# Softmax denominators of two attentions inverted token-major, with a new order of steps

### Which function is being tuned?

```python
xn = layernorm(x)
x = x + attn0(xn) + block0(xn)     # causal attention; block0 = causal attention + 8 experts, top 2
xn = layernorm(x)
x = x + attn1(xn) + moe1(xn)       # full attention; 8 experts, top 2

# each attention, per head
p = exp(q @ k.T * scale - rowmax)
heads = (p @ v) / p.sum(-1)        # the denominators that the change concerns
out = concat(heads) @ w_out
```

### What was edited?

The denominators are first brought to a token-major layout: for each tile of 128 tokens, "heads_sum" multiplies the sums by 8 columns of the identity, which leaves a PSUM tile of 128 tokens by 8 heads. VectorE inverts this (32 elements per partition for four token tiles, 16 for two) and copies each inverse to 16 neighbouring columns. "heads_spread" then turns each 128x128 tile back by a product with the identity, and VectorE multiplies the result with the sums. The constant matrix `spread` is no longer made on GpSimd. The order of all steps (`SCORE`), the zero products (`WARM`) and their number at the start (`EARLY`) are new too.

```diff
-EARLY = 11
+EARLY = 15
+PAIR_HEADS = P // VALUE_ROWS
 WARM = {
-    ('max', 0, 2, 0, 1, 0): 7, ('max', 0, 1, 1, 2, 1): 5, ('expert_out', 0, 1, 0, 0): 1, ('turn', 0, 'y'): 17,
-    ('max', 0, 0, 3, 1, 0): 2, ('max', 0, 1, 2, 0, 0): 2
+    ('max', 0, 1, 0, 0, 0): 3, ('max', 0, 1, 0, 2, 1): 2, ('max', 0, 1, 0, 3, 1): 1, ('max_turn', 0, 1, 0): 3,
...
+    ('scores', 0, 2, 1, 3, 0): 2, ('expert_out', 0, 1, 1, 0): 2
 }
-    constants = [("masks", 0), ("bias_parts", 0), ("spread", 0)]
+    constants = [("masks", 0), ("bias_parts", 0)]
-        by_tensor = [("heads_spread", b, u, pair) for pair in range(QUADS // 2)]
+        by_tensor = [(kind, b, u, pair) for pair in range(QUADS // 2) for kind in ("heads_sum", "heads_spread")]
 SCORE = """
-AAAAA1CCBLA5A2M2AM5ABKKKAKNCAM2M4A3M4M2A6BA0M2T5M0M2AAM5M2D1M5S0S2M5M0S2AM4T6S0M2M4NVCKM2S0VM4WKM2S4M0S4T6M2M0VM4M2S
...
+AAAAA4A5BCCA3KM5AAAM2KKM5AM2M4CA0M2D1A6T4M5M3M0KCS5M3M5S0M3A2M0M5AS3VAM3S0AT2M5S0KM2M5S0D4S0M2KVNM5S0VM2VS0M4T6S2M0S
...
 # VectorE
+                elif kind == "heads_sum":
+                    u, pair = step[2:]
+                    sums = bank(step)[:, 0:query_tiles(u) * PAIR_HEADS].rearrange("p (t h) -> p t h", h=PAIR_HEADS)
+                    eng.reciprocal(sum_inv[:, pair, 0:query_tiles(u), :], sums).then_inc(vector_done.sem, 1)
+                    order.work_freed[step] = vector_done.count()
+                    eng.wait_ge(vector_done.sem, order.work_freed[step])
+                    wide = heads_inv[:, 0:query_tiles(u) * P].rearrange("p (h r) -> p h r", r=VALUE_ROWS)
+                    narrow = sum_inv[:, pair, 0:query_tiles(u), :].rearrange("p t h -> p (t h)")
+                    eng.tensor_copy(wide, narrow.unsqueeze(2).to_broadcast([P, query_tiles(u) * PAIR_HEADS, VALUE_ROWS]))\
+                       .then_inc(vector_done.sem, 1)
+                    order.dve[step] = vector_done.count()
                 elif kind == "heads_spread":
...
-                    eng.reciprocal(heads_inv[:, some], bank(step)[:, some]).then_inc(vector_done.sem, 1)
...
-                    eng.tensor_tensor(heads_of[pair][:, some], head_sums[:, q % 2, some], heads_inv[:, some], ALU.mult)\
+                    eng.tensor_tensor(heads_of[pair][:, some], bank(step)[:, some], head_sums[:, q % 2, some], ALU.mult)\
                        .then_inc(vector_done.sem, 1)
 # TensorE
-                elif kind == "heads_spread":
+                elif kind == "heads_sum":
                     u, side = step[2:]
                     eng.wait_ge(scalar_done.sem, order.act["values", b, u, 2 * side + 1, TILES - 1])
-                    eng.wait_ge(spread_made.sem, 1)
                     q = order.head_pairs.index(step[1:])
-                    some = slice(0, query_tiles(u) * P)
-                    columns(bank(step)[:, some], spread[:, :], head_sums[:, q % 2, some]).then_inc(work_full.sem, 1)
+                    dst = bank(step)
+                    for t in range(query_tiles(u)):
+                        ins = columns(dst[:, t * PAIR_HEADS:(t + 1) * PAIR_HEADS], head_sums[:, q % 2, t * P:(t + 1) * P],
+                                      ident[:, SUM_COL:P:VALUE_ROWS])
+                    ins.then_inc(work_full.sem, 1)
+                    work_full.count()
+                elif kind == "heads_spread":
+                    u, side = step[2:]
+                    eng.wait_ge(vector_done.sem, order.dve["heads_sum", b, u, side])
+                    dst = bank(step)
+                    for t in range(query_tiles(u)):
+                        some = slice(t * P, (t + 1) * P)
+                        ins = columns(dst[:, some], heads_inv[:, some], ident[:, :])
+                    ins.then_inc(work_full.sem, 1)
                     work_full.count()
```

More of the change, by code:

```diff
@@ L70 @@
 WARM = {
-    ('max', 0, 2, 0, 1, 0): 7, ('max', 0, 1, 1, 2, 1): 5, ('expert_out', 0, 1, 0, 0): 1, ('turn', 0, 'y'): 17,
-    ('max', 0, 0, 3, 1, 0): 2, ('max', 0, 1, 2, 0, 0): 2
+    ('max', 0, 1, 0, 0, 0): 3, ('max', 0, 1, 0, 2, 1): 2, ('max', 0, 1, 0, 3, 1): 1, ('max_turn', 0, 1, 0): 3,
+    ('max', 0, 1, 1, 0, 0): 2, ('max', 0, 1, 1, 2, 0): 1, ('max', 0, 1, 1, 3, 0): 3,
+    ('scores', 0, 1, 0, 1, 0): 1, ('max_turn', 0, 1, 1): 1, ('max', 0, 1, 2, 3, 0): 1,
+    ('max', 0, 1, 2, 3, 1): 1, ('scores', 0, 1, 1, 1, 1): 1, ('scores', 0, 1, 2, 0, 0): 1,
+    ('scores', 0, 1, 2, 1, 1): 1, ('turn', 0, 'y'): 18, ('expert_in', 0, 1, 0, 0): 1, ('max', 0, 2, 0, 1, 1): 2,
+    ('expert_in', 0, 1, 1, 0): 1, ('max', 0, 2, 1, 0, 0): 2, ('max', 0, 2, 1, 0, 1): 5,
+    ('expert_out', 0, 1, 0, 0): 2, ('scores', 0, 2, 0, 0, 0): 2, ('values', 0, 2, 0, 0): 1,
+    ('max', 0, 2, 2, 0, 1): 4, ('values', 0, 2, 0, 1): 2, ('values', 0, 2, 0, 3): 2,
+    ('scores', 0, 2, 1, 3, 0): 2, ('expert_out', 0, 1, 1, 0): 2
 }
@@ L126 @@
 SCORE = """
-AAAAA1CCBLA5A2M2AM5ABKKKAKNCAM2M4A3M4M2A6BA0M2T5M0M2AAM5M2D1M5S0S2M5M0S2AM4T6S0M2M4NVCKM2S0VM4WKM2S4M0S4T6M2M0VM4M2S
[L128 to L131, removed]
+AAAAA4A5BCCA3KM5AAAM2KKM5AM2M4CA0M2D1A6T4M5M3M0KCS5M3M5S0M3A2M0M5AS3VAM3S0AT2M5S0KM2M5S0D4S0M2KVNM5S0VM2VS0M4T6S2M0S
+4M2VM4LM0S2S5M2VBT4M5S0M2VVS5M0S2WM5M0S3M5VT2LS3M0VM3WS0M5VS2M0H4S5VS0M2S4H6S2S0M4VS2M5S0VNVVT5S2M0S5H4VS0M2S5H4M0S5
+H3S5S0T4LVFVVS3M5S0VS2S5FS0VF4VLVM2S5S0F4VE5M0VE2E5M0LM2WFFVO4O5T6HS0E2E4WWE0O2VO3S1S5O4S2S0WE5E2E0O4VF2S4O3VO2VWS4R
+3E1WE5E3HHE0E5HHE2E0O6VO3KO2O0HO2O4O6H5O3FFF2F0I2F4D6G5FI0FM2FKM5GM0M3YI5GKI0T4M5M0J2S3M5M0J2S3VM5S0M2VT1J4S5M2VM0VM
+4S2J6S0M2T4VS0M5S2M0J4VS5S0J2VT4VS2S5G0VVG2S0VS3VS1S5H0VJ3VVVH6H4J1H6GH5
 """
@@ L193, in __init__ @@
         singles = {"turn", "project", "max_turn", "out_project", "route", "route_turn",
-                   "route_bias", "heads_spread"}
+                   "route_bias", "heads_sum", "heads_spread"}
         self.work, self.pair = {}, {}
@@ L329, in build @@
         heads_raw = sb("heads_raw", [P, TILES * P])
-        spread = sb("spread", [P, P])
+        sum_inv = sb("sum_inv", [P, 2, TILES, PAIR_HEADS])
         heads_den = sb("heads_den", [P, HALF])
@@ L394, in build @@
         bias_landed = signal("bias_landed", 16)
-        spread_made = signal("spread_made")
         keys_cleared = signal("keys_cleared")
@@ L666, in _ @@
                     some = slice(0, query_tiles(u) * P)
-                    if pair:
-                        eng.wait_ge(vector_done.sem, order.dve["heads_spread", b, u, 0])
-                    eng.reciprocal(heads_inv[:, some], bank(step)[:, some]).then_inc(vector_done.sem, 1)
-                    order.work_freed[step] = vector_done.count()
-                    eng.wait_ge(vector_done.sem, order.work_freed[step])
-                    eng.tensor_tensor(heads_of[pair][:, some], head_sums[:, q % 2, some], heads_inv[:, some], ALU.mult)\
+                    eng.tensor_tensor(heads_of[pair][:, some], bank(step)[:, some], head_sums[:, q % 2, some], ALU.mult)\
                        .then_inc(vector_done.sem, 1)
-                    order.dve[step] = vector_done.count()
+                    order.work_freed[step] = order.dve[step] = vector_done.count()
                 elif kind == "out_project":
@@ L1139, in _ @@
                         closed_sum.append(step)
+                elif kind == "heads_sum":
+                    u, side = step[2:]
+                    eng.wait_ge(scalar_done.sem, order.act["values", b, u, 2 * side + 1, TILES - 1])
+                    q = order.head_pairs.index(step[1:])
+                    dst = bank(step)
[4 more added lines that the diff above has]
+                    work_full.count()
                 elif kind == "heads_spread":
                     u, side = step[2:]
-                    eng.wait_ge(scalar_done.sem, order.act["values", b, u, 2 * side + 1, TILES - 1])
-                    eng.wait_ge(spread_made.sem, 1)
-                    q = order.head_pairs.index(step[1:])
-                    some = slice(0, query_tiles(u) * P)
-                    columns(bank(step)[:, some], spread[:, :], head_sums[:, q % 2, some]).then_inc(work_full.sem, 1)
+                    eng.wait_ge(vector_done.sem, order.dve["heads_sum", b, u, side])
[4 more added lines that the diff above has]
+                    ins.then_inc(work_full.sem, 1)
                     work_full.count()
@@ L1341, in _ @@
                     bias_split.count()
[L1342 to L1347, removed]
                 elif kind == "route_turn":
```

### What did one profiled run look like?

The page is one execution under the profiler, slowest core; times in us unless marked ns, Lnnn a source line. Parts: engine busy times, 40 slices in busy tenths (PEclk is TensorE's granted clock), DMA queues, the critical chain, the costliest instruction groups (busy, mean ns, idle before and its releaser), DMA issues.

```text
span 206.7 us, 6606 instructions; the slowest of 8 cores (201.6 to 206.7 us)
## 1 busy us (share of the span) xinstructions
PE 178.5 (86%) x2807; PEld 101.1 (49%) x2807; DVE 132.8 (64%) x260; ACT 117.1 (57%) x149; POOL 67.2 (33%) x151
## 2 busy tenths in 40 slices
PE   7586886889999997999999999977998599879991
PEld 2133343343434252588786668765873333333360
DVE  3479798998999987706602202222255898998554
ACT  5944346846796877584597786220400805557950
POOL 5677204944455566112146221000001034410200
PEclk9979999999999998899999999997899999999999
DMA  3779450410064535000001001350000340000000
GB/s 78 212 248 238 116 156 5 132 36 10 0 132 117 177 71 141 0 3 3 3 0 41 3 0 39 75 204 6 0 3 3 103 127 5 6 10 11 6 5 25
DMA packets 11214, 13.18 MB, mean 64 GB/s; under 512 B 3496, under 2 KB 9440, under 8 KB 11120
## 3 DMA queue, kind: packets, MB, share of 16 engines
q1 hardware_dynamic: 10032, 11.84, 21.2%
q10 hardware_dynamic: 1152, 0.92, 1.8%
HBM read 6.93 MB, written 0.16 MB: 34 GB/s over the span
## 4 chain that ended last, share of the span: by engine, by line
PE 55%; DVE 30%; issue 7%; ACT 2%; POOL 2%; DMA 2%; SPq 0%; DVEq 0%; ACTq 0%
PE psum L988 22%; DVE neg_max L632 18%; PE psum L1130 8%; PE psum L993 5%; PE psum L1109 4%; PE psum L995 4%; PE psum L1079 4%; PE psum L994 4%; PE psum L1002 2%; ACT probs L918 2%; DMA x_in<-x 2%; PE psum L1035 1%; DVE heads_inv L669 1%; DVE rest L600 1%; DVE normed_h L516 1%
## 5 line engine op out<-in xcount | busy, mean ns | idle before, releaser
L918 ACT ACTIVATE probs<-psum 128x1024 f32<-128x1024 f32 (+1 forms) x64 | 56.3, 919 | 28.9 <-PE psum L1109 28.6
L632 DVE TENSOR_REDUCE neg_max<-psum 128x2 f32<-128x1024 f32 (+2 forms) x64 | 66.7, 1086 | 4.9 <-PE psum L1083 4.5
L958 ACT ACTIVATE probs<-psum,col 128x512 f32<-128x512 f32 (+1 forms) x40 | 23.6, 644 | 26.0 <-PE psum L995 17.9
L1130 PE MATMUL psum<-probs,v_ones 128*32 128x256 f32 (+3 forms) x384 | 33.8, 435 | 0.1
L988 PE MATMUL psum<-expert_w_out,probs 128*32 128x128 f32 x1024 | 30.8, 274 | 2.4 <-issue 2.4
L988 PEld LDWEIGHTS psum<-expert_w_out,probs 128*32 128x32 f32 x1024 | 27.6, 110 | 5.2 <-issue 5.1
L814 DVE SCALAR_TENSOR_TENSOR acc<-psum,gate,acc 128x128 f32<-128x128 f32 x32 | 9.8, 347 | 31.4 <-PE psum L988 31.4
L1326 POOL TENSOR_SCALAR_AFFINE_SELECT probs<-probs 128x512 f32<-128x512 f32 x32 | 20.9, 661 | 23.0 <-ACT probs L918 22.8
L1109 PE MATMUL psum<-q_stack,k_stack 64*128 64x256 bf16 (+3 forms) x192 | 22.3, 295 | 4.7 <-DVE neg_max L632 1.5
L1079 PE MATMUL psum<-k_stack,q_stack 64*128 64x512 bf16 (+3 forms) x136 | 19.8, 315 | 3.5 <-DVE neg_max L632 2.4
L1109 PEld LDWEIGHTS psum<-q_stack,k_stack 64*128 64x128 bf16 x192 | 7.1, 94 | 22.3 <-issue 7.5
(11 more groups left out here) (163 smaller groups left out, 226.9 us busy)
## 6 DMA issues: line engine op xcount, KB each, us to landing
raw_in<-w_expert_in SPq DMA_DIRECT2D x4, 512.0 KB, 5.3
expert_w_out<-w_expert_out SPq DMA_DIRECT2D x4, 512.0 KB, 6.5
k_stack<-part SPq DMA_DIRECT2D x14, 128.0 KB, 2.4
q_stack<-part SPq DMA_DIRECT2D x10, 128.0 KB, 2.3
projs<-proj SPq DMA_DIRECT2D x1, 512.0 KB
q_stack<-k_stack SPq DMA_DIRECT2D x4, 128.0 KB, 5.5
k_stack<-part ACTq DMA_DIRECT2D x4, 128.0 KB, 3.4
win<-w_in SPq DMA_DIRECT2D x1, 512.0 KB, 5.7
```

The costliest lines, as they stand in the source:

```text
L632: eng.tensor_reduce(neg_max[:, q % 2, :, xs[0]:xs[-1] + 1, i], src, AX_X, ALU.max, negate=True).then_inc(vector_done.sem, 1)
L918: eng.activation(dst, src, ACT.Exp, scale=SCALE).then_inc(probs_ready.sem, 1)
L958: ins = eng.activation(probs[:, order.slot[step[:-1]], 2 * k + f, some], two_banks(step)[:, f, some], ACT.Gelu_apprx_tanh if layer else AC ...
L1130: ins = eng.matmul(sum_bank[COLUMN * c:COLUMN * c + V_COLS, q0:q1], v_ones[u][:, j, g // 2 * QH + c, col0:col0 + V_COLS], probs[:, order.s ...
```

### What were the times without the change?

| | |
|---|---|
| time, median of 3 runs | 206.12 us (206.09 to 208.5) |
| time of the profiled execution | 208.42 us |
| its span, slowest core (core 3) | 206.7 us |
| spans of the eight cores | 201.6 to 206.7 us |
| TensorE (PE) busy | 178.5 us, 86% |
| VectorE (DVE) busy | 132.8 us, 64% |
| ScalarE (ACT) busy | 117.1 us, 57% |
| GpSimd (POOL) busy | 67.2 us, 33% |
| chain of waits | PE 55%, DVE 30%, issue 7% |

### Did it help?

New time over old: 0.9472, so faster.

The changed kernel takes 196.26 us (median of 4 runs, 195.51 to 198.11) beside 206.57 us for the kernel before (206.09 to 208.5). The ratio is 0.9472, with a 95% interval of 0.9378 to 0.9566: 5.3% faster, where 203.0 us was forecast. The profiled execution took 195.52 us; its spans run from 190.1 to 193.8 us.

The account below looks back on a forecast made before the run. VectorE and TensorE were taken as nearly full from 15 to 77 us, TensorE alone to 137, the last 7.7 us as a serial chain. Gains of 2.3, 0.6 and 0.2 us made 3.1: 203.0 us, between 200.0 and 206.4.

Parts of the forecast that it names:

- The pieces: Replaced instructions: short reciprocals 0.35 and 0.25 us, copies at most 0.77 and about 0.42; VectorE gains 6.6 us in all.
- added products: TensorE, both attentions: 16 more instructions per 256 columns, 0.62 us, up to 3.5 in all, 2.3 of it before 77 us.
- The first attention's stage: Before 77 us: VectorE falls by 4.4 us, TensorE rises by 2.3; row maxima moved into freed time gain 2.3 us.
- The stretch of the experts: From 77 to 137 us: TensorE alone is full and nothing of the change lies there.
- The last layer: Between 168 and 199 us, VectorE partly on the chain: 0.6 us gained; at the end itself 0.2 us more.
- At the end itself: Last serial chain: 1.76 us goes; 0.25 + 0.42 + 0.62 and three handovers of some 0.1 us come; 0.2 us gained.
- The way to the other side: TensorE, 23.01 of 24 us busy, takes added products and round trips on its path, the order hides none: 208 us.

### Why was the prediction wrong?

The prediction forecast 203.0 us with a range from 200.0 to 206.4; the kernel took 196.26 (before: 206.57). The direction was right and the size was not; a change within 2% was held likelier (0.61) than a gain of more (0.33).

The main cause of the outcome is the new order of steps together with the two parts that it is laid for, the short division and the new zero products. None of the three parts gains alone: the new division alone took 209.13 us and was slower than the kernel before by 0.8%, the new order alone 212.97 us and was slower by 2.6%, the new zero products alone 213.26 us and were slower by 2.8%. With order and zero products but the wide reciprocals the kernel was 0.9% faster, with order and division but the old zero products 3.1% faster, with all three 5.2 to 5.3%. The new division and the new zero products together in the old order were not run, so it is shown for each of the two alone, but not for both at once, that they need the new order.

Point by point, by one core of each kernel whose granted clock stayed near full (201.6 us before, 191.4 after; the 10.2 us between them are 1.2 in the start, 2.6 in the first attention's stage, 3.9 in the middle and 2.5 in the last layer):

- **The pieces: right on VectorE, too dear on TensorE.** The short reciprocals were estimated at 0.35 and 0.25 us and took 0.35 and 0.26. The widening copy was bounded at 0.77 and 0.42 us and took 0.43 and 0.29. The Trainium skill, "VectorE: DVE Perf Modes", section "Mode 2×_2P — use both read ports for one tensor", states that an operation with a single source in SBUF can yield two results a cycle even in fp32; the trace agrees, 427 ns for this copy against 692 ns for the product of the same width. TensorE was charged with up to 3.5 us of added products (0.62 us for each of six lots of 256 columns makes 3.7); the new ones take 4.9 us and the old ones that go took 3.4, so 1.5 are added.
- **The first attention's stage: right in size, incomplete in its ground.** The prediction took 2.3 us of the freed VectorE time, by row maxima that a new order moves into it; the stage fell from 59.4 to 56.8 us. It did not see that the wide reciprocal cost almost nothing where it stood: TensorE waited 0.3 us for what came of it in that stage, and with the division alone the stage took 60.8 us. In the new order, with the wide reciprocal put back in this attention alone, TensorE waits 6.3 us for it and for the row maxima behind it, and the stage takes 63.0 us. That the sizes agree is partly luck. TensorE was called nearly full from 15 to 77 us, yet it was busy 30.77 of the 38 us up to 53. The 2.3 us set against the gain as added products were 0.9, and 4.5 us of added zero products (6.35 for 1.86), which the sum left out, fitted in.
- **The stretch of the experts: the step that failed.** "From 77 to 137 us TensorE alone is full, and nothing of the change lies there." The order was relaid there too, and "full" hid idle time: the stage between the block's attention and the last layer fell from 77.6 to 73.7 us, and on the slowest cores from 83.2 to 76.0. It took 77.5 us with the new division alone and 77.5 with the new zero products alone, both in the old order. In the new order it took 74.5 with the old division, 74.3 to 76.1 with the old zero products and 76.7 with both old. So the new order brings about 1 us by itself and 2 to 3 with either of the other parts. What it fills is the time of the normalization at the start of the stage. With the old order TensorE waited there for the normalized tokens and then for their transposed form, as these rows of the kernel before show (core 2, 75.9 to 153.5 us; what it waited for: us, times, longest):

```profile
PE psum L1035 <- DVE normed_h L516: 1.3, 3, 0.8
PE psum L988 <- DVE normed_T_a L537: 0.4, 1, 0.4
```

  The wait for the normalized tokens is listed on all 24 cores of the three profiles with the old order and on none of the 48 of the six with the new one. The windows from the fourth to the eighth us of the stage show it, before on core 2 and on core 3, after on core 5 (busy us of PE, PEld, DVE, ACT and POOL, then the granted clock):

```profile
79.90:83.90 4.00, 2.99 (x54) 1.24 (x54) 3.93 (x8) 2.00 (x3) 1.82 (x3) 1.00 0.10 38
79.30:83.30 4.00, 3.39 (x50) 1.54 (x54) 3.93 (x8) 1.99 (x3) 1.79 (x3) 0.72 0.35 105
76.10:80.10 4.00, 4.00 (x84) 1.82 (x80) 3.93 (x9) 3.99 (x6) 1.44 (x4) 1.00 1.02 282
```

  On core 3, one of five such cores before, the granted clock also fell at the gap (0.72); after, it stayed at 1.00 on all eight cores through the first 8 us. Over the whole stage TensorE was idle 2.5 us before (77.6 less 75.08 busy) and 0.75 after. Of the 3.9 us this explains 1.8; the other 2.1 are TensorE time that the stage has less, with about as many instructions, and why stays open.
- **The last layer: too small.** 0.2 us at the end and 0.6 before it were forecast; the stage fell from 48.1 to 45.6 us. At the end itself 0.84 us went: the sum took off the reciprocal of 1.76 us, but not the old product of 0.64 ahead of it, which a product of 0.31 replaced, and the copy was 0.29 and not 0.42. With the wide reciprocals in the new order it took 46.6, so the division is worth 1.0 us. With the zero products of before it took 47.5 to 47.7 us on the six cores with a clock of 0.92 to 0.96. These two losses were measured apart and need not add.
- **The start: left out.** The first row maximum came 1.2 us earlier, at 15.3 us instead of 16.5. The granted clock was 0.89 in the first 15 us on both of these cores, so this 1.2 us is not the clock's and its cause stays open. Over all cores that clock was 0.77 to 1.00 before (1.00 on one core), 0.89 to 1.00 after (1.00 on five) and 0.75 to 0.89 in the changed kernel with the old zero products. The prediction gave the zero products no term at all.
- **The way to the other side: there in number, not in mechanism.** The prediction named 208 us for the case that TensorE takes the added products on its own path and the order hides none. The new division in the old order took 209.13 us; but in its first attention's stage TensorE was busy only 0.4 us more (51.41 for 50.99), while the stage took 1.4 us more, most of it in waits.

The sum gave 3.1 us where these two cores differ by 10.2, and the range was too narrow, because the sum contained only the replaced instructions; a new order of all steps was treated as what makes freed time usable, not as a change of its own.

### What carries over to other kernels?

Before counting an engine's freed time as a gain, look at who waited for the instruction that goes, and for what follows it on its own engine: the two wide reciprocals of the first attention were 6.7 us of VectorE time for which TensorE waited 0.3, the last one of 1.76 us kept it waiting 1.8 at the end, and replacing all four in the old order made the kernel 0.8% slower. When a diff also lays the order of steps anew, cost the order by itself: add up the waits of the full engine over the whole span, in the stages without a changed instruction as well. Zero products belong to the order that they were placed for: the same 28 of them, 7.02 us, lie in a last layer of 45.6 us in one kernel and of 52.7 us in the other.

### What did the runs show of the hardware?

On some cores the granted clock fell to about 0.81 shortly before or in the last layer and stayed there to the end, though TensorE had work: on core 1 in one execution of the changed kernel it was busy for all of the 4 us from 150 to 154 us, and from 154 on the clock was 0.81. This is neither 1.00 nor 0.50 of full speed (2.4 and 1.2 GHz). In that execution it made the last layers of cores 0 and 1 3.3 and 3.7 us longer (48.9 and 49.3 for 45.6 us), and in the run with the wide reciprocal in the first attention it took cores 0 to 3. The kernel before showed a clock of 1.00 from 150 to 194 us on every core in its profiled execution; in another, of 223.51 us, its cores 0 and 1 had a mean of 0.81 over the whole span. What sets it off was not tried.

The Trainium skill, "TensorE: Matmul & The Clock Gate", section "Seeing it yourself", tells of a peak-current limit that takes a whole die to 13/16 of the full clock, a third state beside the two. The level agrees with the 0.81 above. That a whole die goes does not: in one execution cores 0 and 1 ran at 0.84 over the last layer, and cores 2 and 3 of the same die at 1.00.
